# Attention in one slot per pair of heads with the values at its end, and expert weights turned by VectorE and laid out by four transfers

## The chip, the core and the metric

The kernel runs on one core of a Trainium2 chip. A core has five engines that each run their own instruction stream and meet by semaphores: TensorE (PE, matrix products and transposes into the eight PSUM banks of 128 partitions x 512 fp32 numbers), VectorE (DVE), ScalarE (ACT), GpSimd (POOL) and SyncE (SP, which issues transfers). A tensor in on-chip memory has 128 partitions. The metric is the time of one execution on the device, in microseconds; the median of several runs is compared.

## The reference

One transformer block with adaptive layer norms, for a batch of 8 rows of 512 tokens with 128 features. `sa, ca, ga, sb, cb, gb` are shifts, scales and gates made from a small conditioning vector.

```
h = layernorm(x) * (1 + ca) + sa
# attention: 16 heads of 64
q, k, v = h @ Q_w + Q_b, h @ K_w + K_b, h @ V_w + V_b
scores = softmax(where(causal, -1e5, q @ k.T / 8))
x = x + ga * (concat(scores @ v) @ O_w + O_b)
h = layernorm(x) * (1 + cb) + sb
# four rounds over the same 4 experts, F = 512, two of four chosen per token
for r in range(4):
    logits = cur @ Wg[r] + bg[r]
    cw = softmax over the two largest logits, zero for the others
    y[e] = gelu(cur @ W1[e] + b1[e]) @ W2[e] + b2[e]
    cur = cur + sum over e of cw[:, e] * y[e]
x = x + gb * cur            # cur starts as h
```

## The kernel before

**Attention.** A row of the batch is 512 tokens in four tiles of 128 (`TILES`). The 16 heads go in 8 pairs (`PAIRS`); the two heads of a pair stand in partitions 0 to 63 and 64 to 127 of `q_sb` and `k_sb`. A pair takes two steps `u` of the function `step(b, u)`, which each engine has in its own form, and which runs written out for row 0, in a hardware loop for rows 1 to 6, and written out again for row 7. The table `ORDER` sets in which order an engine serves the parts of a step. The parts, for TensorE:

- `scores(b, pair, i)`: query tile i against its 128 (i + 1) keys, for both heads; each head uses 64 rows of the array. They go to banks 2 and 3. `TILE_ORDER` gives tiles 0 and 3 to even steps and 1 and 2 to odd ones.
- `turn(b, u, c)`: one head's probabilities are transposed in three chunks of 4, 3 and 3 tiles, into banks 4 and 5 in turn.
- `items`: one product of a list `ITEMS`, which computes q, k or v of later pairs (split into high and low halves, hence three matmuls of 512 columns, lines 451 to 453), or transposes a normalised row (`h`, `h2`, line 548). Banks 0 and 1 in turn.
- `values(b, pair, part)`: transposed probabilities times v, each head in 64 columns of the array, into bank 6; part 0 (512 columns) in the even step, part 1 (384, 256, 128) in the odd one.
- `project`: the output projection of an earlier pair, added up in bank 7.

Behind a score tile VectorE takes the row minima of the negated scores (`minima`, line 858, which also writes `neg_s`), ScalarE the exponentials into `prob` (line 723), VectorE the reciprocals of the sums (`inverse`, 872), GpSimd multiplies `prob` by them (`normalise`, 1129, four tiles at a time). ScalarE copies the first chunk of four tiles out of PSUM into `pt` (735), VectorE the other two (865). ScalarE evacuates q and v and the values (`att`, 729), VectorE k (842), and GpSimd splits `att` into high and low parts (1136, 1138). Once per row of the batch there are the transposes of `gated` (540), two groups of moments (877 to 885), two normalisations (890) and two modulations (847, 906). Every engine runs its list in order and waits where the next entry isn't ready.

**Experts.** Two rows of the batch go together; a round of eight units (`UNITS`: two rows x four experts) runs 16 times. A unit is 12 products of 512 columns for `hidden` (612 to 614) and 12 for `expert` of the unit before (636 to 638). TensorE computes the logits (`gate`, 597), VectorE turns them into `cw2`, the weight of each expert for each token with tokens in partitions. For the product with `y` they are needed with tokens along the row: TensorE transposes `cw2` (`turn_weights`, 622), ScalarE copies and halves it (`copy_weights`, 790), SyncE writes `cwT` to DRAM (424) and reads each expert's row back into all partitions (`cwb`, 427). `shares` (1023) multiplies with it two units later.

Of the kernel before, what the change touches and what calls it, by code (L numbers as in the profile page):

```python
# [6 lines left out]
ACT = mybir.ActivationFunctionType  # L7
# [15 lines left out]
def adaln_block(nc, ins, out):  # L23
# [30 lines left out]
        [("k", 2, 0), ("v", 3, 0)],  # L54
        [("q", 3, 0)],
        [("k", 3, 0)],
        [("q", 4, 0), ("v", 4, 0)],
        [("k", 4, 0)],
        [("q", 5, 0), ("v", 5, 0)],
        [("k", 5, 0)],  # L60
        [("q", 6, 0), ("v", 6, 0)],
        [("k", 6, 0), ("v", 7, 0)],
        [("q", 7, 0), ("h2", 0, -1)],
        [("k", 7, 0), ("h", 0, 1)],
        [("q", 0, 1)],
        [("k", 0, 1), ("v", 0, 1)],
        [("q", 1, 1), ("v", 1, 1)],
        [("k", 1, 1)],
        [("q", 2, 1), ("v", 2, 1)],
# [3 lines left out]

    ORDER = {
        "pe": (
            [("scores", 0), ("turn", 0), ("turn", 1), ("items", 0), ("scores", 1), ("turn", 2), ("items", 1),
             ("values", 0), ("project", 0)],
            [("scores", 0), ("turn", 0), ("turn", 1), ("items", 0), ("turn", 2), ("scores", 1), ("items", 1),
             ("values", 0)],
        ),  # L80
        "act": (
            [("turn", 0), ("scores", 0), ("items", 0), ("items", 1), ("scores", 1)],
            [("turn", 0), ("scores", 0), ("scores", 1), ("items", 0), ("values", 0), ("items", 1)],
        ),
        "dve": (
            [("scores", 0), ("turn", 1), ("items", 0), ("inverse", 0), ("scores", 1), ("items", 1), ("turn", 2)],
            [("scores", 0), ("turn", 1), ("items", 0), ("inverse", 0), ("scores", 1), ("items", 1), ("turn", 2)],
        ),
# [3 lines left out]
    ACT_ITEMS = ("q", "v")  # L92
    TILE_ORDER = ((0, 3), (1, 2))


    AT = {
        "project6": 0, "project7": 2, "gate": 3, "add": 4, "moments2": 4,
        "root2": 7, "normal2": 7, "moments1": 6, "root1": 7, "normal1": 8,
    }

    FLAT = [(step, item) for step in range(H) for item in ITEMS[step]]
    assert len(FLAT) % 2 == 0
    H_STEP = next(step for step, item in FLAT if item[0] == "h")

# [4 lines left out]
    with ExitStack() as whole:  # L109
# [142 lines left out]
        def bank_of(n):  # L252
            return ps[n % 2]

        def bank_free(eng, n, b):

            back = n - 2
            while True:
                step, (kind, index, rel) = FLAT[back % len(FLAT)]
                row = b + rel + (back // len(FLAT))  # L260
                if there(row):
                    break
                back -= 2
                if back < -2 * len(FLAT):
                    return
            after(eng, act_item[kind] if kind in ACT_ITEMS else dve_item[kind], nth(kind, index, row))

        first = {}
        for n, (step, item) in enumerate(FLAT):
            first.setdefault(step, n)  # L270

        def items(b, u):
            return [(first[u] + i, kind, index, b + rel)
                    for i, (kind, index, rel) in enumerate(ITEMS[u]) if there(b + rel)]

        def scored(b, u):

            pair = u // 2 + 1 + u % 2
            return (b, pair) if pair < PAIRS else (b + 1, pair - PAIRS)

        def scored_before(b, u):

            return scored(b, u - 1) if u else scored(b - 1, H - 1)

        def tile_count(b, pair, i, h):

            half = 0 if i in TILE_ORDER[1] else 1
            return ((b * PAIRS + pair) * 2 + half) * 4 + TILE_ORDER[1 - half].index(i) * 2 + h

        def half_count(b, pair, u):  # L290

            return (b * PAIRS + pair) * 2 + 1 - u % 2

        def weighted(b, u):

            return (b, u // 2 - 1) if u >= 2 else (b - 1, PAIRS - 1)
# [10 lines left out]
        with ExitStack() as ctx:  # L307
# [20 lines left out]
            cw2 = sb(ctx, "cw2", [P, TILES, E])  # L328
            cwT = [sb(ctx, f"cwT{k}", [E, S]) for k in range(ROWS)]
# [11 lines left out]
        pe_cwT = sem("pe_cwT")  # L341
# [5 lines left out]
        act_cwT = sem("act_cwT")  # L347
# [23 lines left out]
        GATE = 11  # L371
# [19 lines left out]
        def _(sp):  # L391
# [57 lines left out]
        def _(pe):  # L449
# [11 lines left out]
            for j in range(6):  # L461
                last = nc.tensor.matmul(ps[3][:, j * B:(j + 1) * B], wmod_raw[:, j * D:(j + 1) * D], siluT, start=True, stop=True)
            last.then_inc(su_pe, 1)

            def item(b, n, kind, index, row):
                bank_free(pe, n, b)
                bank = bank_of(n)
# [13 lines left out]
                if kind in ("h", "h2"):  # L481
                    turn_normal(kind, row, bank)

            def scores(b, pair, i):
                if i == TILE_ORDER[1][0]:
                    for kind in ("q", "k"):
                        after(pe, act_item[kind] if kind in ACT_ITEMS else dve_item[kind], nth(kind, pair, b))
                after(pe, dve_min, tile_count(b, pair, i, 0))
                tok, keys = slice(i * P, (i + 1) * P), slice(0, (i + 1) * P)
                for h in range(2):  # L490
                    half = slice(DH * h, DH * (h + 1))
                    nc.tensor.matmul(ps[2 + h][:, keys], q_sb[pair % 2][half, tok], k_sb[pair % 2][half, keys],  # L492
                                     start=True, stop=True).then_inc(pe_s, 1)

            def values(b, pair, part):
                if part == 0:
                    if pair % (PAIRS // 2) == 0:
                        after(pe, act_item["v"], nth("v", TILES * (pair * 2 // PAIRS) + TILES - 1, b))
                    after(pe, act_pt, (b * PAIRS + pair) * 2 + 2)
                    after(pe, act_att, b * PAIRS + pair)  # L500
                else:
                    after(pe, dve_pt, (b * PAIRS + pair) * 4 + 4)
                for j in ((0,) if part == 0 else (1, 2, 3)):
                    for h in range(2):
                        head = pair * 2 + h
                        v = slice(head % (H // 2) * DH, (head % (H // 2) + 1) * DH)
                        last = nc.tensor.matmul(ps[6][h * DH:(h + 1) * DH, j * P:S], v_sb[head * 2 // H][:, j, v],  # L507
                                                pt[head % 4][:, PT_OFF[j]:PT_OFF[j] + S - j * P],
                                                start=(j == 0), stop=(j == 3))
                if part == 1:  # L510
                    last.then_inc(pe_pv, 1)

            def turn(b, u, c):
                if c == 0:
# [736 lines left out]
```

## Time and profile before

| | us |
|---|---|
| median of 3 runs | 1540.72 (1540.67 to 1541.1) |
| profiled execution | 1541.04 |
| its span | 1539.3 |
| attention, by the timeline | first product at 13.5, first product of the experts at 764.0 |
| TensorE busy | 1495.2 (97%) |
| ScalarE busy | 1073.7 (70%) |
| VectorE busy | 1024.4 (67%) |
| GpSimd busy | 648.4 (42%) |

The span goes from the first to the last instruction that the profiler saw; the execution is 1.7 us longer. The matmul records overlap, since a matmul's record goes on while the next one runs: what one costs is the distance of the starts, or its piece in the chain of waits. Line numbers are those of the kernel before.

### The profile page before, as it was taken

The numbers are of one execution on the slowest core, as the hardware profiler recorded it, in microseconds if no ns is written. First come the engines' busy times: TensorE is split into PE (matmuls) and PEld (weight loads), VectorE is DVE, ScalarE is ACT, GpSimd is POOL, SyncE is SP. The second block draws the span as 40 slices with busy tenths as digits, with TensorE's granted clock in tenths as the row PEclk, the third lists the DMA queues.
The fourth block names the chain that finished last, engine by engine and source line by source line (L and its number), as shares of the span: only waits on it lengthen the run. The fifth ranks groups of instructions, "written<-read, shape, count | busy, mean of one in ns | idle before, by whom it ended". The sixth has DMA issues, their size and how long they took to land.

```text
span 1539.3 us, 28200 instructions
## 1 busy us (share of the span) xinstructions
PE 1495.2 (97%) x7694; PEld 1036.4 (67%) x7694; DVE 1024.4 (67%) x2737; ACT 1073.7 (70%) x2460; POOL 648.4 (42%) x875
## 2 busy tenths in 40 slices
PE   6999999999999999999899999999999999999998
PEld 3555555555555555555478887878878788788886
DVE  4666757666675766766567676666766667767665
ACT  4666666666666666666567877878778787787775
POOL 3554555555555655655523323223232232232332
PEclk9999999999999999999999999999999999999999
DMA  7000000000000000000011111101111011110111
GB/s 175 2 1 1 2 1 0 1 0 0 1 0 1 0 0 1 0 1 1 1 50 34 55 45 46 63 28 55 52 38 62 28 55 55 35 62 32 51 56 42
DMA packets 35623, 43.64 MB, mean 28 GB/s; under 512 B 11285, under 2 KB 16970, under 8 KB 35530
## 3 DMA queue, kind: packets, MB, share of 16 engines
q1 hardware_dynamic: 35386, 42.28, 8.6%
q14 instruction: 69, 0.57, 0.1%
q8 instruction: 24, 0.39, 0.1%
q10 hardware_dynamic: 144, 0.39, 0.1%
HBM read 40.31 MB, written 2.36 MB: 28 GB/s over the span
## 4 chain that ended last, share of the span: by engine, by line
PE 83%; issue 7%; POOL 2%; DVE 2%; ACT 2%; DVEq 0%; POOLq 0%; ACTq 0%
PE bank L492 12%; PE bank L523 10%; PE bank L507 10%; PE bank L636 6%; PE bank L612 6%; PE bank L638 6%; PE bank L637 6%; PE bank L614 6%; PE bank L613 6%; PE bank L451 5%; PE bank L453 4%; PE bank L452 4%; POOL cur L1188 2%; PE bank L597 1%; PE bank L622 1%
## 5 line engine op out<-in xcount | busy, mean ns | idle before, releaser
L1015 DVE TENSOR_TENSOR hid_lo<-bank,hid_hi 128x512 fp32r<-128x512 f32 x512 | 340.8, 688 | 223.9 <-ACT hid_hi L780 215.4
L775 ACT ACTIVATE bank<-bank,biasT 128x512 f32<-128x512 f32 x512 | 340.0, 664 | 169.4 <-PE bank L614 166.9
L1188 POOL TENSOR_TENSOR cur<-cur,share 128x512 f32<-128x512 f32 x128 | 165.0, 1289 | 519.4 <-DVE share L1023 519.2
L723 ACT ACTIVATE prob<-neg_s,negmax 128x256 f32<-128x256 f32 (+3 forms) x512 | 284.0, 558 | 137.4 <-DVE negmax L858 137.3
L858 DVE CUSTOM_DVE_ANT_0 neg_s<-bank,mask 128x256 f32<-128x256 f32 (+3 forms) x512 | 238.2, 490 | 212.8 <-PE bank L492 142.5
L1129 POOL TENSOR_SCALAR prob<-prob,rinv 128x256 f32<-128x256 f32 (+3 forms) x512 | 262.8, 532 | 180.9 <-DVE rinv L872 179.2
L780 ACT CAST hid_hi<-bank 128x512 fp32r<-128x512 f32 x512 | 290.9, 602 | 0.0
L492 PE MATMUL bank<-k_sb,q_sb 64*128 64x256 f32 (+3 forms) x1024 | 209.0, 485 | 6.9 <-DVE negmax L858 6.6
L612 PE MATMUL bank<-cur_hi,w_hi 128*128 128x512 f32 x512 | 204.7, 400 | 9.5 <-DVE hid_lo L1015 7.7
L636 PE MATMUL bank<-hid_hi,w_hi 128*128 128x512 f32 x512 | 204.4, 399 | 1.3 <-DVE share L1023 1.3
L613 PE MATMUL bank<-cur_lo,w_hi 128*128 128x512 f32 x512 | 201.0, 393 | 0.0
L614 PE MATMUL bank<-cur_hi,w_lo 128*128 128x512 f32 x512 | 200.9, 392 | 0.0
L638 PE MATMUL bank<-hid_hi,w_lo 128*128 128x512 f32 x512 | 200.8, 392 | 0.0
L637 PE MATMUL bank<-hid_lo,w_hi 128*128 128x512 f32 x512 | 200.5, 392 | 0.0
L523 PEld LDWEIGHTS bank<-ident,prob 128*128 128x128 f32 x1280 | 140.2, 140 | 88.0 <-issue 55.9
L523 PE MATMUL bank<-ident,prob 128*128 128x128 f32 x1280 | 192.3, 281 | 2.1 <-ACT pt L735 1.4
L507 PE MATMUL bank<-pt,v_sb 128*64 128x512 f32 (+3 forms) x1024 | 166.1, 445 | 0.9 <-ACT att L729 0.9
L865 DVE COPY pt<-bank 128x384 f32<-128x384 f32 x256 | 142.0, 555 | 24.1 <-PE bank L523 20.9
L492 PEld LDWEIGHTS bank<-k_sb,q_sb 64*128 64x128 f32 x1024 | 77.6, 185 | 79.0 <-issue 66.7
L735 ACT COPY pt<-bank 128x512 f32<-128x512 f32 x128 | 75.0, 586 | 68.5 <-PE bank L523 68.5
L612 PEld LDWEIGHTS bank<-cur_hi,w_hi 128*128 128x128 f32 x512 | 96.9, 189 | 30.7 <-DVE hid_lo L1015 5.5
L638 PEld LDWEIGHTS bank<-hid_hi,w_lo 128*128 128x128 f32 x512 | 96.9, 189 | 21.3
(125 smaller groups left out, 1947.7 us busy)
## 6 DMA issues: line engine op xcount, KB each, us to landing
cwb<-expert_weights SPq DMA_DIRECT2D x128, 256.0 KB, 3.7
out_x<-x_sb SPq DMA_DIRECT2D x8, 256.0 KB, 2.3
w_raw<-in_L_ffn_W SPq DMA_DIRECT2D x1, 1024.0 KB, 13.4
prob<-in_L_attn_Q_w SPq DMA_DIRECT2D x1, 512.0 KB, 5.7
prob<-in_L_attn_K_w SPq DMA_DIRECT2D x1, 512.0 KB, 7.4
prob<-in_L_attn_V_w SPq DMA_DIRECT2D x1, 512.0 KB, 4.4
prob<-in_L_attn_O_w SPq DMA_DIRECT2D x1, 512.0 KB, 5.9
expert_weights<-cwT SPq DMA_DIRECT2D x32, 8.0 KB
```

Of the source, the lines that this page charges most:

```text
L492: nc.tensor.matmul(ps[2 + h][:, keys], q_sb[pair % 2][half, tok], k_sb[pair % 2][half, keys], start=True, stop=True).then_inc(pe_s, 1)
L507: last = nc.tensor.matmul(ps[6][h * DH:(h + 1) * DH, j * P:S], v_sb[head * 2 // H][:, j, v], pt[head % 4][:, PT_OFF[j]:PT_OFF[j] + S - j * P],
L523: last = nc.tensor.transpose(bank[:, z * P:(z + 1) * P], prob[:, u % 4, col:col + P], ident[:, :])
L612: nc.tensor.matmul(ps[c][:, :], w1_hi[:, e, w], cur_hi[k][:, :], start=True, stop=False)
L613: nc.tensor.matmul(ps[c][:, :], w1_hi[:, e, w], cur_lo[k][:, :], start=False, stop=False)
L614: nc.tensor.matmul(ps[c][:, :], w1_lo[:, e, w], cur_hi[k][:, :], start=False, stop=True).then_inc(pe_hid, 1)
L636: last = nc.tensor.matmul(y[:, :], w2_hi[:, e, c, :], hid_hi[n % 2][:, c, :], start=(c == 0), stop=False)
L637: last = nc.tensor.matmul(y[:, :], w2_hi[:, e, c, :], hid_lo[n % 2][:, c, :], start=False, stop=False)
L638: last = nc.tensor.matmul(y[:, :], w2_lo[:, e, c, :], hid_hi[n % 2][:, c, :], start=False, stop=(c == FC - 1))
L775: nc.scalar.activation(ps[c][:, :], ps[c][:, :], ACT.Gelu_apprx_tanh, bias=biasT[:, b1:b1 + 1]).then_inc(act_hid, 1)
L780: nc.scalar.copy(hid_hi[n % 2][:, c, :], ps[c][:, :]).then_inc(act_hi, 1)
L1015: nc.vector.tensor_tensor(hid_lo[n % 2][:, c, :], ps[c][:, :], hid_hi[n % 2][:, c, :].bitcast(F32), ALU.subtract).then_inc(dve_lo, 1)
```

## The change

**In attention** a pair of heads takes one slot instead of two steps. TensorE's list for a slot has the scores of tiles 1 and 2 first, then the ten transposes of one head, the scores of tiles 0 and 3, the ten of the other head, all items of the slot (mostly q, k and one v), the projection, and all four sizes of values as one piece at the end. The values of a slot belong to the pair whose transposes stood in the slot before. Banks are given out anew: tiles 0 and 1 of the scores use banks 0 and 1, tiles 2 and 3 banks 2 and 3, the items the same four, the three chunks of a head banks 4, 5 and 6, and the values bank 4.  VectorE's work that comes once per row is gathered at places inside slots 2, 3, 4 and 5.

**Among the experts** the transposes on TensorE and ScalarE's copy are gone. VectorE transposes `cw2`, now 128 x 32, in blocks of 32 x 32; the factor 0.5 goes into `chosen`. The result has the 128 tokens of a tile in four groups of 32 partitions, so SyncE writes it to DRAM with four transfers of 16 rows of 32 numbers.

```diff
     ORDER = {
-        "pe": (
-            [("scores", 0), ("turn", 0), ("turn", 1), ("items", 0), ("scores", 1), ("turn", 2), ("items", 1),
-             ("values", 0), ("project", 0)],
-            [("scores", 0), ("turn", 0), ("turn", 1), ("items", 0), ("turn", 2), ("scores", 1), ("items", 1),
-             ("values", 0)],
-        ),
...
+        "pe": [("scores", 1), ("scores", 2), ("turn", 0), ("turn", 1), ("turn", 2), ("scores", 0), ("scores", 3),
+               ("turn", 3), ("turn", 4), ("turn", 5), ("items", 0), ("project", 0), ("rows", 0), ("values", 0)],
+        "act": [("scores", 1), ("turn", 0), ("scores", 2), ("scores", 0), ("scores", 3), ("turn", 3), ("items", 0),
+                ("values", 0)],
+        "dve": [("rows", 0), ("scores", 1), ("scores", 2), ("turn", 1), ("turn", 2), ("scores", 0), ("scores", 3),
+                ("turn", 4), ("inverse", 0), ("rows", 1), ("turn", 5), ("items", 0), ("rows", 2), ("inverse", 1)],
+        "pool": [("rows", 0), ("split", 0), ("inverse", 0), ("inverse", 1)],
     }
...
-    TILE_ORDER = ((0, 3), (1, 2))
+    TILE_ORDER = (1, 2, 0, 3)
+    H_SLOT = 6
...
+            def values(b, s):
+                row, pair = weighted(b, s)
...
+                if there(b):
+                    after(pe, act_pt, b * H + 2 * s + 2)
...
+                for j in range(TILES):
                     for h in range(2):
...
+                        last = nc.tensor.matmul(ps[4][h * DH:(h + 1) * DH, j * P:S], v_sb[head * 2 // H][:, j, v],
...
             def turn(b, u, c):
-                if c == 0:
+                if u % 2 == 0 and c == 0:
                     after(pe, pool_prob, (b * PAIRS + u // 2) * 2 + 2)
-                if c == 2:
-                    after(pe, act_pt, b * H + u + 1)
+                    after(pe, act_att, b * PAIRS + u // 2 - 1)
+                elif c == 0:
+                    after(pe, act_pt, b * H + u)
                 else:
-                    after(pe, dve_pt, (b * H + u) * 2 + c - 1)
-                bank = ps[4 + (u * 3 + c) % 2]
+                    after(pe, dve_pt, (b * H + u - 1) * 2 + c)
...
+            def rows_(b, s, i):
+                if (s, i) == (2, 0) and there(b - 1):
                     gate_attention(b - 1)
+                if (s, i) == (2, 1) and there(b - 1):
                     add_attention(b - 1)
+                if (s, i) == (3, 0) and there(b - 1):
                     after(dve, dve_x1, b)
                     moments(b - 1, bn2, mv2, ve2, dve_bn2, dve_ve2)
+                if (s, i) == (3, 0) and there(b + 1):
+                    moments(b + 1, bn1, mv1, ve1, dve_bn1, dve_ve1)
+                if (s, i) == (4, 1) and there(b - 1):
                     normalise(b - 1, norm2, mv2, rstd2, pool_rstd2, dve_norm2)
+                if (s, i) == (4, 1) and there(b + 1):
                     normalise(b + 1, norm1, mv1, rstd1, pool_rstd1, dve_norm1)
+                if (s, i) == (4, 2) and there(b - 1):
+                    modulate2(b - 1, ps[3])
+                if (s, i) == (5, 2) and there(b + 1):
+                    modulate1(b + 1)
...
             def spread(k, q):
-                sp.wait_ge(act_cwT, q * ROWS + k + 1)
-                sp.dma_start(cw_dram[k], cwT[k][:, :]).then_inc(cw_out, 16)
-                sp.wait_ge(cw_out, (q * ROWS + k) * 16 + 16)
+                sp.wait_ge(dve_gate, (q * ROWS + k) * GATE + GATE)
+                for g in range(TILES):
+                    sp.dma_start(cw_dram[k].rearrange("e (t g x) -> g t e x", g=TILES, x=32)[g],
+                                 cwT[k][32 * g:32 * g + TILES * E, :]).then_inc(cw_out, 16)
+                sp.wait_ge(cw_out, (q * ROWS + k) * (16 * TILES) + 16 * TILES)
...
-                    if e == 1 and c == 1:
-                        turn_weights(n, q)
...
             def weights(n, q):
                 dve.wait_ge(act_tanh, q * ROWS + n // E + 1)
...
+                dve.wait_ge(dve_gate, done * GATE + GATE - 1)
+                after(dve, cw_out, (done - 1) * (16 * TILES))
+                nc.vector.transpose(cwT[n // E][:, :], cw2[:, :]).then_inc(dve_gate, 1)
```

TensorE's list in row 0, where values begin (an even and an odd step). Before, line 492 is scores, 523 transposes of `prob`, 451 to 453 items, 507 values:

```order
L523 MATMUL bank<-ident,prob 128x128 x3
L492 MATMUL bank<-k_sb,q_sb 128x384 x2
L451 MATMUL bank<-wv_hi,h_hi 128x512
L452 MATMUL bank<-wv_lo,h_hi 128x512
L453 MATMUL bank<-wv_hi,h_lo 128x512
L507 MATMUL bank<-pt,v_sb 64x384 x2
L507 MATMUL bank<-pt,v_sb 64x256 x2
L507 MATMUL bank<-pt,v_sb 64x128 x2
L492 MATMUL bank<-k_sb,q_sb 128x128 x2
L523 MATMUL bank<-ident,prob 128x128 x7
L451 MATMUL bank<-h_hi,wk_hi 128x512
```

After (458 scores, 489 transposes, 403 to 405 items, 474 values):

```order
L474 MATMUL bank<-pt,v_sb 64x512 x2
L474 MATMUL bank<-pt,v_sb 64x384 x2
L474 MATMUL bank<-pt,v_sb 64x256 x2
L474 MATMUL bank<-pt,v_sb 64x128 x2
L458 MATMUL bank<-k_sb,q_sb 128x256 x2
L458 MATMUL bank<-k_sb,q_sb 128x384 x2
L489 MATMUL bank<-ident,prob 128x128 x10
L458 MATMUL bank<-k_sb,q_sb 128x128 x2
L458 MATMUL bank<-k_sb,q_sb 128x512 x2
L489 MATMUL bank<-ident,prob 128x128 x10
L403 MATMUL bank<-h_hi,wq_hi 128x512
```

Scores of two tiles now stand together twice per pair, the values stand in one piece right ahead of them, and the transposes stand in tens.

VectorE's list behind the scores of 512 keys, before (858 minima, 865 copy of a chunk, 842 key copy, 872 reciprocal):

```order
L865 COPY pt<-bank 128x384
L842 TENSOR_SCALAR k_sb<-bank,biasT 128x512
L872 RECIPROCAL rinv<-sums 128x2x2
L858 ISA neg_s,negmax<-bank,mask 128x512
L858 ISA negmax 128x1
L858 ISA neg_s,negmax<-bank,mask 128x512
L858 ISA negmax 128x1
L865 COPY pt<-bank 128x384
```

After (793, 800, 778 and 806 are the same four):

```order
L793 ISA neg_s,negmax<-bank,mask 128x512
L793 ISA negmax 128x1
L793 ISA neg_s,negmax<-bank,mask 128x512
L793 ISA negmax 128x1
L800 COPY pt<-bank 128x384
L806 RECIPROCAL rinv<-sums 128x2x2
L800 COPY pt<-bank 128x384
L778 TENSOR_SCALAR k_sb<-bank,biasT 128x512
L806 RECIPROCAL rinv<-sums 128x2x2
```

Before, a reciprocal follows a key copy ahead of the scores of 512; now the key copy and both reciprocals of the pair stand behind the minima of all four tiles, the second reciprocal last.

VectorE among the experts after the change (951 makes the weights, 955 transposes them in blocks, 959 makes the low part of `hidden`):

```order
L945 SCALAR_TENSOR_TENSOR gap<-pair_sum,logit 128x16
L1033 TENSOR_TENSOR w_lo<-w_raw,w_hi 128x512 x2
L959 TENSOR_TENSOR hid_lo<-bank,hid_hi 128x512 x3
L951 SCALAR_TENSOR_TENSOR cw<-th,chosen 128x16
L955 STREAM_TRANSPOSE cwT<-cw 128x32
L959 TENSOR_TENSOR hid_lo<-bank,hid_hi 128x512 x5
```

The block transpose stands right behind the weights, one unit ahead of the place where TensorE transposed them.

## Rows read from the trace of the kernel before

**Rows 1.** The page, busy time of each engine, its share of the span, instructions.

```profile
PE 1495.2 (97%) x7694; PEld 1036.4 (67%) x7694; DVE 1024.4 (67%) x2737; ACT 1073.7 (70%) x2460; POOL 648.4 (42%) x875
```

**Rows 2.** Stretch table, 100 to 700 us: busy us (instructions), granted clock, DMA share, GB/s.

```profile
100.00:700.00 600.00, 597.40 (x3426) 334.71 (x3424) 398.45 (x1389) 386.32 (x1109) 334.89 (x544) 1.00 0.00 1
```

**Rows 3.** Instructions of line 540, the transposes of `gated`, with first and last start.

```profile
L540 PE MATMUL bank<-ident,gated x32: 271/273/332, 143.9 to 783.8; 128*128 128x128 f32 x32
```

**Rows 4.** Chain of waits, 402 to 415 us: start us, us, what.

```profile
403.22 0.63 PE bank L492 x4
403.85 0.91 PE bank L523 x7
...
405.46 0.33 PE bank L523 x3
405.79 0.84 PE bank L492 x4
406.63 1.45 PE bank L507 x12
408.08 0.42 PE bank L492 x4
...
410.12 1.06 PE bank L492 x4
411.18 0.48 PE bank L523 x3
411.65 1.01 PE bank L507 x4
412.66 0.43 PE bank L451
413.09 0.23 PE bank L452
```

**Rows 5.** Timeline, attention: start us, us, engine, line, instruction, idle before it.

```profile
404.03 0.42 DVE L858 CUSTOM_DVE_ANT_0 neg_s<-bank,mask 128x256 f32<-128x256 f32 x1 [1.94 <-PE bank L492]
...
404.47 0.59 ACT L735 COPY pt<-bank 128x512 f32<-128x512 f32 x1 [1.12 <-PE bank L523]
...
404.96 0.51 ACT L723 ACTIVATE prob<-neg_s,negmax 128x256 f32<-128x256 f32 x1
...
410.07 0.62 POOL L1136 TENSOR_SCALAR att_hi<-att 128x512 fp32r<-128x512 f32 x1 [2.26 <-ACT att L729]
410.15 0.75 DVE L842 TENSOR_SCALAR k_sb<-bank,biasT 128x512 f32<-128x512 f32 x1
...
412.02 2.06 POOL L1129 TENSOR_SCALAR prob<-prob,rinv 128x256 f32<-128x256 f32 x4
...
436.20 0.86 DVE L877 BATCH_NORM_STATS2 bn<-x_sb 128x6 f32 x4
...
437.98 0.42 DVE L858 CUSTOM_DVE_ANT_0 neg_s<-bank,mask 128x256 f32<-128x256 f32 x1 [0.19 <-issue]
...
441.67 1.10 DVE L890 TENSOR_SCALAR norm<-x_sb,mv,rstd 128x128 f32 x4
...
755.31 0.65 PE L507 MATMUL bank<-pt,v_sb 128*64 128x512 f32 x2 [0.88 <-ACT att L729]
```

**Rows 6.** Timeline of VectorE and TensorE at a turn of the row loop.

```profile
489.98 0.29 DVE L858 CUSTOM_DVE_ANT_0 neg_s<-bank,mask 128x128 f32<-128x128 f32 x1 [2.41 <-issue]
...
490.75 1.13 PE L492 MATMUL bank<-k_sb,q_sb 64*128 64x512 f32 x4 [0.50 <-DVE negmax L858]
```

**Rows 7.** Chain of waits among the experts.

```profile
870.98 0.44 PE bank L622 x4
```

**Rows 8.** Timeline of VectorE among the experts.

```profile
869.91 0.17 DVE L1010 SCALAR_TENSOR_TENSOR cw<-th,chosen 128x16 f32<-128x16 f32 x1
```

**Rows 9.** Waits of TensorE and SyncE: us in total, times, longest.

```profile
PE bank L597 <- POOL cur_lo L1182: 4.3, 3, 1.4
...
SPq L427 <- DMA expert_weights<-cwT: 33.3, 32, 1.1
```

More of the change, by code:

```diff
@@ L250, in nth, with items, bank_of, scored @@
             return b * per_row + index + 1
[L252 to L283, printed above, removed]
-        def tile_count(b, pair, i, h):
[L287 to L296, printed above, removed]
+        def items(b, s):
+            return [(kind, index, b + rel) for kind, index, rel in ITEMS[s] if there(b + rel)]
+        def bank_of(kind, index):
+            return {"q": 0, "k": 1, "v": 3 if index == 1 else 2, "h": 3, "h2": 3}[kind]
+        def scored(b, s):
+            return (b, s + 1) if s + 1 < PAIRS else (b + 1, 0)
+        def weighted(b, s):
+            return (b, s - 1) if s else (b - 1, PAIRS - 1)
+        def projected(b, s):
+            return (b, s - 2) if s >= 2 else (b - 1, PAIRS + s - 2)
+        def tile_count(b, pair, i, h):
+            return (b * PAIRS + pair) * 8 + TILE_ORDER.index(i) * 2 + h
         ROWS = 2
@@ L582, in _ @@
+            step(-1, 5)
+            pe.wait_ge(ld_bias, 16 * 6)
+            nc.tensor.transpose(ps[4][:, 0:NROWS], rows, ident[0:NROWS, 0:NROWS]).then_inc(su_pe, 1)
+            for s in (6, 7):
+                step(-1, s)
+            for s in range(PAIRS):
+                step(0, s)
             with pe.Fori(1, B - 1) as b:
-                for u in range(H):
-                    step(b, u)
-            for u in range(H):
-                step(B - 1, u)
+                for s in range(PAIRS):
+                    step(b, s)
@@ L587, in _ @@
+            for s in range(PAIRS):
+                step(B - 1, s)
             step(B, 0)
-            step(B, 1)
             def gate(k, r, q):
@@ L932, in step @@
-                if u == AT["normal1"] and there(b + 1):
+                if (s, i) == (4, 1) and there(b + 1):
                     normalise(b + 1, norm1, mv1, rstd1, pool_rstd1, dve_norm1)
+                if (s, i) == (4, 2) and there(b - 1):
+                    modulate2(b - 1, ps[3])
+                if (s, i) == (5, 2) and there(b + 1):
+                    modulate1(b + 1)
+            def step(b, s):
+                for part, i in ORDER["dve"]:
+                    if part == "scores" and there(scored(b, s)[0]):
+                        minima(*scored(b, s), i)
+                    if part == "turn" and there(b):
+                        turned(b, 2 * s + i // 3, i % 3)
+                    if part == "inverse" and there(scored(b, s)[0]):
+                        inverse(*scored(b, s), i)
+                    if part == "items":
+                        for kind, index, row in items(b, s):
+                            if kind == "k":
+                                key(index, row)
+                    if part == "rows":
+                        rows_(b, s, i)
```

382 lines of the change are left out of this document (153 added, 229 removed), and 8 rows, old and new, of the table ITEMS.

## Prediction

> **What bounds the kernel now.** I read the page first: TensorE is busy for 97% of the span, no other engine for more than 70% [rows 1]. The stretch table shows that this is no average over unlike stages: from 100 to 700 us, inside attention, TensorE is busy for 597.4 of 600 us at a granted clock of 1.00, with 398 us of work on VectorE beside it [rows 2]. So TensorE is the bound, and an edit is worth what it takes off TensorE's own stream, unless it makes TensorE wait.
>
> A row of the batch is one set of transposes of `gated`: eight sets from 143.9 to 783.8 us [rows 3], so a row takes 639.9 / 7 = 91.4 us and a pair of heads 11.4 us.
>
> Then I read the chain of waits over one pair [rows 4], because there TensorE's order is changed. Here the reader is to see that the same work costs more at a border. Scores (64 rows of the array per head) and values (64 columns per head) use the array in parts; products and transposes use it whole. I call an unbroken stretch of scores and values a run. Ten transposes stand there as 7 and 3: three behind a product take 0.33 us, three behind scores 0.48, so 0.15 more. The projection's first product behind values takes 0.43 us, its second 0.23, so 0.20 more. Within a run nothing is added: scores over 384 keys, values (12 passes) and scores over 128 keys take 0.84, 1.45 and 0.42 with no piece between. So **a run costs 0.15 us with transposes behind it and 0.20 with a product behind it**.
>
> **The change, part by part.**
>
> *Order in attention.* This pair has the runs scores 256; scores 384, values, scores 128; scores 512; values 512. Three at 0.15 and one at 0.20 are 0.65 us. In six of eight pairs a value item or the transposes of `norm` stand between scores 384 and the values: a fifth run, 0.85 (by 0.20). Mean 0.80 us. After, a slot has two runs, values with scores 256 and 384, and scores 128 with 512, both with transposes behind: 0.30 us. Saved: 0.50 us per pair.
>
> *Values in one piece.* Now they stand as 1.01 us (512 columns) and 1.45 (384, 256, 128) [rows 4]. Two passes, both heads in parallel, at 0.83 ns a column (two cycles of 2.4 GHz) are 0.85 us for 512 and 1.28 for the other three together; the rest is 0.16 and 0.17. No row shows all four joined, so the bounds of the gain are 0 and 0.16; I take 0.15, since the three sizes that are joined carry the rest only once.
>
> Together 0.65 us per pair; 64 pairs: **41.6 us less**. The number of matmuls in attention stays.
>
> *New waits.* I lay one slot out from the rows (us from its start): scores 256 and 384 (0.63, 0.84) to 1.48, ten transposes (0.91 + 0.33) to 2.72, scores 128 and 512 (0.42, 1.06) to 4.20, ten transposes to 5.44, three items of 3 x 0.23 to 7.5, projection to 8.2, values (1.01 + 1.45 - 0.15) to 10.5; with the row's own transposes 10.7 on average. Against it [rows 5]:
> - The second ten transposes need ScalarE's copy of the first chunk. VectorE starts a minimum 0.81 after scores 256 begin (403.22 to 404.03) and takes 0.42 and its read-out; two exponentials of 0.51 follow from 1.35, the copy (0.59) ends at 3.0. TensorE asks at 4.20: slack 1.2.
> - Scores 512 need the minima of tile 2: 0.81 + 2 x 0.42 + 2 x 0.5 (estimated from the 0.42) = 2.7, asked at 3.14: slack 0.4.
> - The next slot's transposes need both halves that GpSimd normalises (2.06 each). The second reciprocal stands behind the key copy (0.75, from 7.0) and is done at 7.95; the first reciprocal comes behind the last minimum and a chunk copy, at about 6.4, so the first half runs from 6.5 to 8.6 and the second to 10.6. TensorE asks at 10.7 + 1.48 = 12.2: slack 1.6.
> - They also need bank 4 back: 755.31 shows this wait, 0.88 us behind the end of values. 11.4 against 12.2: slack 0.8.
>
> Two places per row fall short. In slot 3 two groups of moments stand ahead of the minima, 1.8 us each (436.20 to 437.98): from 7.95 they last to 11.55, with waits between them to some 12, so the minima begin about 0.5 late where the slack is 0.4: 0.1 us. In slot 4 two normalisations (1.10 each), a chunk copy (0.55), the key copy (0.75) and the modulation of `h2` (0.8, nearest to the 0.75) stand ahead of the second reciprocal: 6.5 + 2.2 + 0.55 + 0.75 + 0.8 = 10.8; GpSimd ends at 12.9, asked at 12.4: 0.5 us. Eight rows: **5 us more**.
>
> *A wait that goes.* VectorE stands 2.41 us at each turn of the row loop, and TensorE behind it 0.50 [rows 6]. After, the turn falls between 7.95 and the next minimum at 11.6, where VectorE has nothing to do. Six turns: **3 us less**.
>
> *Expert weights.* Four transposes of TensorE go, 0.44 us [rows 7], 32 times: **14.1 us less**. ScalarE loses its copy; VectorE gets a 128x32 block transpose, which the trace doesn't have: between 0.17 (128x16 elementwise) [rows 8] and 0.75 (128x512) [rows 5], nearest the first. It lies on an engine that is 67% busy, beside products of TensorE, so I cost it at nothing; uncovered it would be 32 times its price, 24 us at most. Four transfers replace one. SyncE waits 33.3 / 32 = 1.04 us for that one now [rows 9]. The weights can leave right behind the instruction at 869.91, not after transposes that end at 871.42 and a copy [rows 7, 8], while the share that needs them comes two experts (2 x 24 x 0.23 = 11 us) later: hidden. One part comes back. Three gates wait for `cur_lo`, 4.3 us in all [rows 9], on a chain that started before the removed transposes, so TensorE arrives 0.44 earlier and waits that much more: **1.3 us more**.
>
> *Start and end.* The first products wait for `h_lo` as before, and behind the last scores of 512 the same chain of transposes, values, copy, split and projection leads to the experts. I take 0, within 3 either way.
>
> Sum: -41.6 + 5 - 3 - 14.1 + 1.3 = -52.4, against the profiled execution's 1541.0 us: 1488.6, **1489**. The median of the runs is 1540.7, 0.3 from it.
>
> **A page weighed.** Values run straight into scores 128 in the trace (406.63 + 1.45 = 408.08, [rows 4]), though the one divides the array by columns and the other by rows. The Trainium skill, "TensorEngine Tiling (Array Packing)", Key Properties, says that changing the tiling mode, not just the tile, drains TensorE. By that the join of values and scores would be a border too, 0.15 us for each of 64 pairs, 1498 us. The row does not agree, so this is 3 in 100.
>
> **Rivals.**
> - *Small waits in every slot* (1498 to 1530). ScalarE and VectorE now serve bursts of four score tiles, and one late copy passes on. 0.3 us per slot is 19 us: 1508. For it: four hand-overs per slot with slacks from 0.4 us up, from durations in another order. Against: no engine beside TensorE is over 70% busy. 27 in 100, the case of the page above in it.
> - *VectorE or the transfers late among the experts*: the 14.1 us don't show, 1503. Against: 11 us of room, 1.04 us of transfer. The Trainium skill, "DMA: Bandwidth & Descriptors", names 512 B as the least size for full rate; the new pieces have 128 B. 5 in 100.
> - *Slower.* GpSimd's second half is late. If the split (410.07 to 412.02, 1.95 us) and both halves (4.1) queued behind the second reciprocal at 7.95, they would end at 14.0, 1.8 us after TensorE asks: 64 x 1.8 = 115 us, 1604. It decides once that end passes 13.0, since 0.82 us of wait per pair uses up the 52 us. For it: this reciprocal stands last in VectorE's slot. Against: the first half and the split don't wait for it. 5 in 100.
> - *No change*: the border's price comes back inside the longer runs, and waits take the rest. 3 in 100.
> - *More than forecast* (below 1478): the waits at start and end go too. 8 in 100.
>
> **Numbers.** The forecast's own case, 1478 to 1498: 52 in 100. The range of 8 in 10 is 1474 to 1516: it leaves out the slower case, no change, the upper part of the small waits (9) and the lower tail (3). 0.2% (3 us) is about what a measurement of this kernel can tell from no change. Faster 0.92, same 0.03, slower 0.05.
>
> **What would show it.** A row from one set of `gated` transposes to the next: 86 us instead of 91.4. In the chain, two pieces with 0.15 per pair, values of about 2.3 us. TensorE busy over 99% from 100 to 700 us, with waits for `pt` or `prob` of under 1 us per row. A round of eight experts shorter by 0.88 us. Wrong would be: waits for the chunk copies or for `prob` in each slot; shares that wait for a transfer; a gap where values and scores join.

## The result, and the profile after

The changed kernel takes 1462.1 us (median of 4 runs, 1461.76 to 1463.45) against 1540.91 of the kernel before (1540.67 to 1543.34): a ratio of 0.9487, with a 95% interval of 0.947 to 0.9503. 78.8 us are gone where 52.4 were forecast. The direction was right, and the time lies below the stated range (1474 to 1516). The profiled execution took 1461.95 us, its span 1460.2.

The page of the changed kernel, busy time of each engine, answers to [rows 1]:

```profile
PE 1410.8 (97%) x7566; PEld 1050.8 (72%) x7566; DVE 1014.8 (69%) x2770; ACT 1057.2 (72%) x2428; POOL 650.8 (45%) x875
```

TensorE has 128 matmuls less (the four transposes, 32 times), yet 84.4 us less of busy time. So most of what is gone went with instructions that are all still there. The other engines do what they did.

The stretch table for 100 to 650 us of the changed kernel (TensorE's busy time stands first, the granted clock third from the end) answers to [rows 2]:

```profile
100.00:650.00 550.00, 542.88 (x3446) 356.10 (x3442) 387.89 (x1401) 384.05 (x1113) 336.84 (x547) 1.00 0.00 1
```

TensorE is busy for 98.7% of it, where the prediction asked for over 99%, and at the full clock as before. The instructions of the `gated` transposes and of the first product among the experts, with first and last start, answer to [rows 3]:

```profile
L506 PE MATMUL bank<-ident,gated x32: 270/272/273, 129.6 to 717.5; 128*128 128x128 f32 x32
...
L576 PE MATMUL bank<-cur_hi,w_hi x512: 389/389/765, 698.1 to 1445.5; 128*128 128x512 f32 x171
```

and of the kernel before:

```profile
L612 PE MATMUL bank<-cur_hi,w_hi x512: 387/389/768, 764.0 to 1524.6; 128*128 128x512 f32 x171
```

A row of the batch takes (717.5 - 129.6) / 7 = 84.0 us, was 91.4 and was forecast at 86. Attention ends 65.9 us earlier (764.0 to 698.1; forecast 39.6). From there to the end of the span it was 775.3 us and is 762.1, 13.2 less (forecast 12.8). **The whole surprise lies in attention.**

The chain of waits over a pair of the changed kernel, from the middle of one slot to the middle of the next, answers to [rows 4]. L458 is scores, L489 transposes of `prob`, L474 values:

```profile
412.15 1.31 PE bank L489 x10
413.46 1.28 PE bank L458 x8
414.75 1.24 PE bank L489 x10
...
418.51 2.30 PE bank L474 x16
420.81 1.28 PE bank L458 x8
422.09 1.24 PE bank L489 x10
423.33 1.31 PE bank L458 x8
```

All four sizes of values take 2.30 us, as forecast, and ten transposes behind scores 1.24, which is 10 x 0.109 + 0.15. The scores are what was not forecast. Alone, 256 and 384 keys take 0.63 and 0.84 [rows 4], which is 1.47; as one piece they take 1.28. For 128 and 512 it is 0.42 + 1.06 = 1.48, and again 1.28 (413.46; the 1.31 at 423.33 holds a small wait). A pair is 0.40 us shorter there, and 64 pairs are 25.6 us, where attention gave 26.3 more than was forecast (65.9 against 39.6). That the two come so near is partly luck: other terms were off as well and nearly cancel, as the account below shows.

The chain ahead of the transposes in slot 5, and TensorE's timeline there (last column: idle before, and what ended it):

```profile
404.98 2.55 DVE norm L824 x7
...
408.30 0.74 DVE k_sb L778
409.03 0.72 DVE cur_all L840
409.75 0.10 DVE rinv L806
...
410.04 0.44 POOL prob L1074 x2
...
411.05 1.06 POOL prob L1074 x2
```

```profile
409.62 1.35 PE L458 MATMUL bank<-k_sb,q_sb 64*128 64x256 f32 x8
412.15 1.09 PE L489 MATMUL bank<-ident,prob 128*128 128x128 f32 x8 [1.19 <-POOL prob L1074]
```

This is the stall in slot 4 that was forecast, by the chain that was forecast (both normalisations, the key copy, the modulation, the second reciprocal, GpSimd's half), but it is 1.2 us per row and not 0.5. The waits of the changed kernel (us in total, times, longest), first for it, then those that answer to [rows 9]:

```profile
PE bank L489 <- POOL prob L1074: 11.2, 9, 1.5
...
PE bank L561 <- POOL cur_lo L1132: 4.3, 3, 1.4
```

```profile
SPq L379 <- DMA expert_weights<-cwT: 32.0, 32, 1.1
```

Of the nine waits for `prob`, two stand in row 0, where the timeline has

```profile
28.58 1.31 PE L489 MATMUL bank<-ident,prob 128*128 128x128 f32 x10 [1.52 <-POOL prob L1074]
...
37.57 1.31 PE L489 MATMUL bank<-ident,prob 128*128 128x128 f32 x10 [1.47 <-POOL prob L1074]
```

so the other seven are 11.2 - 3.0 = 8.2 us, 1.17 each. The gates wait for `cur_lo` exactly as they did, and SyncE waits 1.00 us for its four transfers where it waited 1.04 for the one.

### The profile page after: what moved, and what is told of

The parts are those of the page before. It is cut to its first block, busy times and chain, and to the rows that moved or that the text cites. A ratio compares the mean times of both kernels' runs of the same rounds, so it can differ in the third digit from the quotient of the medians.

```text
span 1460.2 us, 27925 instructions
## 1 busy us (share of the span) xinstructions
PE 1410.8 (97%) x7566; PEld 1050.8 (72%) x7566; DVE 1014.8 (69%) x2770; ACT 1057.2 (72%) x2428; POOL 650.8 (45%) x875
## 4 chain that ended last, share of the span: by engine, by line
PE 80%; issue 8%; DVE 4%; POOL 4%; ACT 2%; SPq 0%; DMA 0%; DVEq 0%; POOLq 0%; ACTq 0%
PE bank L489 10%; PE bank L458 10%; PE bank L474 9%; PE bank L591 7%; PE bank L576 7%; PE bank L578 6%; PE bank L577 6%; PE bank L593 6%; PE bank L592 6%; PE bank L405 4%; PE bank L403 4%; PE bank L404 4%; POOL cur L1138 2%; POOL prob L1074 1%; PE bank L561 1%
## 5 line engine op out<-in xcount | busy, mean ns | idle before, releaser
L793 DVE CUSTOM_DVE_ANT_0 neg_s<-bank,mask 128x256 f32<-128x256 f32 (+3 forms) x512 | 231.2, 488 | 170.6 <-PE bank L458 133.2
L727 ACT CAST hid_hi<-bank 128x512 fp32r<-128x512 f32 x512 | 294.5, 612 | 0.0
L489 PEld LDWEIGHTS bank<-ident,prob 128*128 128x128 f32 x1280 | 137.7, 141 | 94.4 <-issue 63.7
L489 PE MATMUL bank<-ident,prob 128*128 128x128 f32 x1280 | 168.0, 278 | 11.2 <-POOL prob L1074 11.2
L458 PE MATMUL bank<-k_sb,q_sb 64*128 64x256 f32 (+3 forms) x1024 | 174.6, 459 | 1.9 <-ACT q_sb L655 1.0
L679 ACT ACTIVATE att<-bank,biasT 128x512 f32<-128x512 f32 x64 | 44.0, 687 | 161.5 <-PE bank L474 161.5
L474 PE MATMUL bank<-pt,v_sb 128*64 128x512 f32 (+3 forms) x1024 | 153.2, 441 | 1.0 <-ACT pt L684 1.0
L800 DVE COPY pt<-bank 128x384 f32<-128x384 f32 x256 | 134.5, 547 | 13.2 <-PE bank L489 13.2
L474 PEld LDWEIGHTS bank<-pt,v_sb 128*64 128x64 f32 x1024 | 68.1, 137 | 91.3 <-issue 80.6
L578 PEld LDWEIGHTS bank<-cur_hi,w_lo 128*128 128x128 f32 x512 | 97.8, 191 | 20.8
## 6 DMA issues: line engine op xcount, KB each, us to landing
w_raw<-in_L_ffn_W SPq DMA_DIRECT2D x1, 1024.0 KB, 12.4
```

The lines of the kernel that those rows point to most:

```text
L458: nc.tensor.matmul(ps[2 * (i // 2) + h][:, keys], q_sb[pair % 2][half, tok], k_sb[pair % 2][half, keys], start=True, stop=True).then_inc(p ...
L474: last = nc.tensor.matmul(ps[4][h * DH:(h + 1) * DH, j * P:S], v_sb[head * 2 // H][:, j, v], pt[head % 4][:, PT_OFF[j]:PT_OFF[j] + S - j * P],
L489: last = nc.tensor.transpose(ps[4 + c][:, z * P:(z + 1) * P], prob[:, u % 4, col:col + P], ident[:, :])
L578: nc.tensor.matmul(ps[c][:, :], w1_lo[:, e, w], cur_hi[k][:, :], start=False, stop=True).then_inc(pe_hid, 1)
L727: nc.scalar.copy(hid_hi[n % 2][:, c, :], ps[c][:, :]).then_inc(act_hi, 1)
```

## Experiments

The times of the kernel before beside these runs were 1541.42 to 1542.16 us. Each diff is against the changed kernel, unless it says otherwise.

**1 and 2. One part alone.** The first kernel has attention of before and the changed experts; the second has the changed attention and the experts of before.

> The attention of the kernel before with the experts of the changed one. If the unforeseen 26 us lie in attention, this part alone is worth what was forecast or what its rounds show (0.93 us per round of eight): 13 to 15 us less, about 1527 us. If they came from the experts (shorter queues, no ScalarE copy), it is worth 30 to 40 us, about 1505.

Measured 1527.05 us (1526.33 to 1531.1), ratio 0.9902 (0.9886 to 0.9919): 14.7 us less.

> The attention of the changed kernel with the experts of the one before. Gain in attention: about 65 us less than the kernel before, 1475. Gain in the experts: about 1501, the forecast's 40 us for attention.

Measured 1477.06 us (1476.82 to 1477.37), ratio 0.958 (0.9564 to 0.9596): 64.7 us less. Together 79.4, against 78.8 for both: the parts add up and do not touch each other. The experts are as forecast; what is left to explain is attention.

**3. Scores apart again.** No two score tiles stand together; each has transposes behind it:

```diff
-        "pe": [("scores", 1), ("scores", 2), ("turn", 0), ("turn", 1), ("turn", 2), ("scores", 0), ("scores", 3),
-               ("turn", 3), ("turn", 4), ("turn", 5), ("items", 0), ("project", 0), ("rows", 0), ("values", 0)],
+        "pe": [("scores", 1), ("turn", 0), ("scores", 2), ("turn", 1), ("turn", 2), ("scores", 0), ("turn", 3),
+               ("scores", 3), ("turn", 4), ("turn", 5), ("items", 0), ("project", 0), ("rows", 0), ("values", 0)],
```

> The changed kernel, but with a chunk of transposes between the two score tiles of each run: TensorE's list is scores 1, turn 0, scores 2, turns 1 and 2, scores 0, turn 3, scores 3, turns 4 and 5. Theory A (a run of scores carries 0.20 us of its own once, however many tiles stand in it): two joins undone cost 2 x (0.15 + 0.20) = 0.70 us per pair, 45 us, 1507. Theory B (only the border with the transposes costs, 0.15 each, as the prediction had it, and the rest came from waits that are gone): 2 x 0.15 x 64 = 19 us, 1481.

Measured 1541.98 us (1540.84 to 1544.55), ratio 1.0 (0.9991 to 1.001): 80 us above the changed kernel, and more than either theory gave. One slot in its chain:

```profile
426.05 0.70 ACT att L679
...
426.88 0.63 PE bank L489 x4
427.51 0.84 PE bank L458 x4
428.36 0.81 PE bank L489 x6
...
429.60 0.42 PE bank L458 x4
430.02 0.59 PE bank L489 x4
430.61 1.06 PE bank L458 x4
431.67 0.81 PE bank L489 x6
```

Every score tile has its full 0.84, 0.42 or 1.06 again, and every group of transposes carries 0.15 to 0.19 over 0.109 each. But the chain also leaves TensorE: the first transposes now stand right behind scores 256 and need bank 4, which holds the values until ScalarE has copied them (0.70). A row takes 93.1 us by its `gated` transposes, 9.1 more. Two borders more per pair at 0.35 are 5.6 of it, which leaves 3.5. The waits account for most of that: TensorE waits 11.3 us for `att` (44 times), which it did not before, and 22.8 us for `prob` instead of 11.2, together 22.9 us or 2.9 a row. The prices fit, but with the waits in it the total proves nothing. So the next runs add a border and move nothing.

**4. A border inside each run of scores, and its control.** One spare transpose of 128 columns between the two score tiles of each run (the output is the same; the bank is overwritten by the scores):

```diff
                     after(pe, dve_min, tile_count(row, pair, i, 0) - 2)
+                if i in (2, 3):
+                    nc.tensor.transpose(ps[2 * (i // 2)][:, 0:P], ident[:, :], ident[:, :])
```

> The changed kernel with one needless transpose (128 columns, overwritten at once) between the two score tiles of each run, two per pair, so that nothing else changes its place. The transposes themselves take 0.109 us each. Theory A (each run of scores carries 0.20 us of its own once): 2 x (0.109 + 0.15 + 0.20) = 0.92 us per pair, 59 us, 1521. Theory B (only the border with the transposes, 0.15): 0.52 us per pair, 33 us, 1495.

Measured 1514.12 us (1512.25 to 1515.84), ratio 0.982 (0.9803 to 0.9836): 52 us above the changed kernel. The control has the same two transposes per pair where no mode changes, next to other transposes:

```diff
                     after(pe, dve_pt, (b * H + u - 1) * 2 + c)
+                if c == 0:
+                    nc.tensor.transpose(ps[4][:, 0:P], ident[:, :], ident[:, :])
```

> The changed kernel with the same two needless transposes per pair, but each ahead of ten transposes, where there is a border already. Both theories: 2 x 0.109 = 0.22 us per pair, 14 us, 1476. It shows what the transposes themselves cost with the waits of this schedule.

Measured 1475.05 us (1473.19 to 1477.24), ratio 0.9559 (0.9543 to 0.9575): 13 us, which is 128 x 0.10. So the place of the spare transposes costs 39 us more than the transposes, where theory A has 45 (59 - 14) and theory B 19 (33 - 14). The chain of the kernel with a border in each run (L460 scores, L456 the spare transpose):

```profile
418.23 0.63 PE bank L460 x4
418.86 0.26 PE bank L456
419.12 0.84 PE bank L460 x4
419.97 1.24 PE bank L491 x10
421.21 0.42 PE bank L460 x4
421.63 0.26 PE bank L456
421.89 1.06 PE bank L460 x4
```

The run of 1.28 has become 0.63 + 0.26 + 0.84 = 1.73, 0.45 more: 0.11 is the transpose, 0.15 what it pays behind scores, 0.19 what the second tile now pays itself. Two per pair, 64 pairs: 58 us. A row went from 84.0 to (770.7 - 138.4) / 7 = 90.3 us, 6.3 more where two borders per pair would be 7.2. A part of it fell into the stall of slot 4: the waits for `prob` are 7.6 us in all, 11.2 in the changed kernel and 10.3 in the control. A theory in which a border costs only the 0.15 of the prediction (33 us) is out.

**5. The same transpose between values and scores.** Here the two theories on the join speak apart: if values and scores 256 share a run, a transpose between them opens a border; if their join is a border already, it adds little beside itself.

```diff
                     after(pe, dve_min, tile_count(row, pair, i, 0) - 2)
+                if i in (1,):
+                    nc.tensor.transpose(ps[2 * (i // 2)][:, 0:P], ident[:, :], ident[:, :])
```

> The changed kernel with one needless transpose per pair between the values and the scores behind them. If values and scores are two modes, so that the border is paid at their join already (what the skill page says), the transpose costs itself and a second border: 0.109 + 0.15 = 0.26 us per pair, 17 us, 1479. If they share a run, as the prediction took it, it also costs the run's own 0.20: 0.46 us per pair, 29 us, 1491.

Measured 1478.95 us (1475.69 to 1479.91), ratio 0.9585 (0.9568 to 0.9602): 17 us above the changed kernel. In its chain:

```profile
431.09 0.26 PE bank L456
431.35 1.28 PE bank L460 x8
```

The scores behind the spare transpose take the 1.28 that they took directly behind values. The added 0.26 is the transpose (0.11) with the price of leaving (0.15). So values do not spare the scores behind them anything: a run ends where values meet scores, and what a tile pays at the start of a run it pays there too. The price of leaving is not seen at this join: it comes only with the spare transpose. The chain before has the same on the values' side: the three sizes take 1.45 us behind scores (406.63) and 1.45 behind a product (417.88).

**6. Values in two pieces.** Values of 512 stand ahead of the projection, the other three sizes behind it:

```diff
-               ("turn", 3), ("turn", 4), ("turn", 5), ("items", 0), ("project", 0), ("rows", 0), ("values", 0)],
+               ("turn", 3), ("turn", 4), ("turn", 5), ("items", 0), ("values", 0), ("project", 0), ("rows", 0), ("values", 1)],
...
-                for j in range(TILES):
+                for j in ((0,) if part == 0 else (1, 2, 3)):
```

> The changed kernel with the projection between the values' 512 columns and their other three sizes. The prediction's prices: 0.20 us for one more border with a product behind it and 0.15 for values that carry their rest twice: 0.35 us per pair, 22 us, 1484. If joining the values brought nothing, 0.20 alone: 1475.

Measured 1488.58 us (1486.3 to 1492.88), ratio 0.9663 (0.9641 to 0.9685): 26.5 us above the changed kernel. Its chain (L477 values):

```profile
455.88 1.01 PE bank L477 x4
456.89 0.43 PE bank L403
457.32 0.23 PE bank L404
...
457.78 1.45 PE bank L477 x12
```

1.01 + 1.45 is 0.16 more than the 2.30 of one piece, and the product behind values takes 0.43 where it takes 0.23 elsewhere: 0.36 per pair, 23 us. That is the prediction's 0.20 and 0.15, and it is how a border between values and a product is priced. The rest, some 3 us, are most likely waits: those for `pt` rise from 1.0 to 4.4 us and those for `prob` from 11.2 to 13.2, while those for `att_lo` fall from 3.0 to 1.1.

**7. The stall of slot 4.** Three orders of VectorE's list. In the first the second reciprocal of each slot moves up to right behind the last chunk copy, and both normalisations of slot 4 stand behind it:

```diff
-                ("turn", 4), ("inverse", 0), ("rows", 1), ("turn", 5), ("items", 0), ("rows", 2), ("inverse", 1)],
+                ("turn", 4), ("inverse", 0), ("rows", 1), ("turn", 5), ("inverse", 1), ("rows", 3), ("items", 0),
+                ("rows", 2)],
...
-                if (s, i) == (4, 1) and there(b - 1):
+                if (s, i) == (4, 3) and there(b - 1):
                     normalise(b - 1, norm2, mv2, rstd2, pool_rstd2, dve_norm2)
-                if (s, i) == (4, 1) and there(b + 1):
+                if (s, i) == (4, 3) and there(b + 1):
```

> The changed kernel, but VectorE does the second reciprocal before the key copy and before the two normalisations of slot 4, which move behind it. If TensorE's wait of about 1.46 us per row ahead of slot 5 (1.67 instead of 0.2 between scores and transposes) comes from the late second reciprocal, it goes: 8 x 1.46 = 11.7 us less, 1450. If the key copy and the modulation of h2, now last, are late for the next slot's scores instead, the wait only changes its place: 1458 to 1463.

Measured 1461.86 us (1459.93 to 1464.17), ratio 0.9483 (0.9467 to 0.9499): no gain. The time is the one expected for a wait that only changes its place, but the place is one that the expectation did not name:

```profile
407.36 1.65 DVE norm L825 x3
...
409.15 0.63 PE bank L515 x4
```

The normalised row comes late for its own transposes (L515), which stand ahead of values. TensorE's waits for `prob` fall from 11.2 to 3.7 us, and those for `norm` rise from 2.1 to 6.1. In the second order only the normalisation of the next row (`norm1`, needed later) stays behind the reciprocal; the other is back in its old place:

```diff
                     normalise(b - 1, norm2, mv2, rstd2, pool_rstd2, dve_norm2)
-                if (s, i) == (4, 1) and there(b + 1):
+                if (s, i) == (4, 3) and there(b + 1):
```

> The changed kernel, but VectorE does the second reciprocal ahead of the key copy, and of slot 4's two normalisations only the first (for h2, which TensorE asks for soonest) stays ahead of it; the second comes behind. If TensorE's 1.25 us of wait per row at the end of scores in slot 5 comes from that late reciprocal, and the wait for norm2 that appeared when both normalisations were moved is gone too: 8 x 1.25 = 10 us less, 1452. If something else is late in its place: 1459 to 1463.

Measured 1459.36 us (1456.3 to 1459.54), ratio 0.9455 (0.9439 to 0.947). The same place in its chain:

```profile
406.21 2.31 PE bank L475 x16
408.52 1.50 PE bank L459 x8
```

The chain stays on TensorE through slot 5; of the stall 0.22 us is left (1.50 where 1.28 is due). A row takes (714.6 - 131.5) / 7 = 83.3 us, 0.7 less, but the first `gated` transposes start at 131.5 and not 129.6. The third order therefore moves the reciprocal up in slot 4 alone (the text recorded for it has other figures for a row, 82.70 and 83.70; by the `gated` transposes it is 83.3 and 84.0):

```diff
+                    if part == "inverse" and i == (1 if s == 4 else 2) and there(scored(b, s)[0]):
+                        inverse(*scored(b, s), 1)
```

> As e8, but the second reciprocal is moved ahead of the key copy in slot 4 alone. In e8 a row of the loop took 82.70 instead of 83.70 us, 8 us in all, and the kernel gained only 3 us, since its first and last rows took some 2 and 1.3 us longer. If the early reciprocal in the other slots costs that at the ends, this gives 1454; if the ends lengthen for another reason, 1459.

Measured 1456.74 us (1456.4 to 1459.48), ratio 0.9457 (0.9443 to 0.9472): the lowest median, 5.4 us under the changed kernel. It does not tell the second and the third order apart: their ratios to the kernel before are 0.9455 and 0.9457, with intervals that overlap. Nor does it decide between its two expectations. Its first `gated` transposes start at 132.2 us, later still, and its timeline shows where the start lengthens:

```profile
29.64 2.39 PE L490 MATMUL bank<-ident,prob 128*128 128x128 f32 x10 [1.50 <-POOL prob L1077]
```

In the changed kernel these ten took 1.31 us (at 28.58). The granted clock from 22 to 33 us is 0.84 here, 0.84 in the second order, 0.86 in the first, and 1.00 in the changed kernel. No new order is needed for this. The control of experiment 4 has 0.85 in the same 11 us, and experiment 2 shows it with the attention of the changed kernel itself: its clock is 0.86 from 33 to 45 us, its second group of transposes took 2.29 us instead of 1.31, and its first `gated` transposes start at 131.5 as well:

```profile
37.79 2.29 PE L489 MATMUL bank<-ident,prob 128*128 128x128 f32 x10 [1.47 <-POOL prob L1086]
```

So some 2 us at the start come and go with the clock from one execution to the next. That is most of what the second order seemed to lose there; its gain in the loop is 7 x 0.7 = 5 us.

## Why the prediction was wrong

**The step that failed** is the term for order in attention, 0.50 us per pair. It took all of a border's price to be what stands on the far side of it: 0.15 on transposes behind, 0.20 on a product behind. The step "Within a run nothing is added" read 0.42 for scores 128 behind values as the bare cost of that tile. But 128 columns in two passes at 0.83 ns are 0.21; the other half of that 0.42 was the price of entering. All four sizes carry it: 0.63, 0.84, 0.42 and 1.06 are each 0.20 to 0.21 above their columns. The prediction did this very sum for values, where it gave 0.16 and 0.17 and a gain of 0.15 for joining them, and not for scores, whose tiles the change also joins. Done there, two joins per pair give 0.40 us and 64 pairs 25.6: the term is 0.90 us per pair and not 0.50, and order and values together are 67.2 us in place of 41.6. Experiment 4 shows the term on the chip: with the joins cut by a spare transpose and nothing moved, 39 us over the control come back, 44 by the chain (58 less the control's 14 for the transposes themselves), of which the entry of the second tiles is 64 x 2 x 0.19 = 24.

**The page.** The prediction weighed what the Trainium skill, "TensorEngine Tiling (Array Packing)", Key Properties, says, that a change of the tiling mode and not just of the tile drains TensorE, and held it against the row, at 3 in 100. Experiment 5 agrees with the page: the join of values and scores is a border, since a transpose put into it adds no second entry. That the array drains there is the page's account of it; the runs show the price and its place. What was wrong with 1498 us was to add its price on top: both kernels have these joins, and the durations read from the rows contained it.

**The stall in slot 4** was named with its place and chain but taken at 0.5 us (5 us with slot 3); it is 1.19 us at 412.15, 8.2 us in seven rows. The lay-out had TensorE ask 10.7 + 1.48 after the slot's start; with both runs of the slot at 1.28 and the next run too it asks 0.6 earlier, and 0.5 + 0.6 is 1.1. So the failed step reached this term as well. The timeline bears it out; the slot starts with the first line, and the second is GpSimd's second half:

```profile
399.04 1.35 PE L458 MATMUL bank<-k_sb,q_sb 64*128 64x256 f32 x8
...
410.04 2.06 POOL L1074 TENSOR_SCALAR prob<-prob,rinv 128x128 f32<-128x128 f32 x4 [2.71 <-DVE rinv L806]
```

GpSimd ends 13.1 us after the start of the slot, where 12.9 was forecast. TensorE asks at 412.15 - 1.19 = 410.96, 11.9 after it, where the lay-out had 12.4. So of the 0.7 us more, 0.5 are TensorE's earlier asking and 0.2 GpSimd's later end. Experiment 7 shows that the wait hangs on VectorE's place for the second reciprocal and the normalisations: moved up, the reciprocal takes the waits for `prob` from 11.2 to 3.7 us.

**Confirmed.** The border prices of 0.15 and 0.20 (experiment 6: 0.36 per pair where 0.35 was due). Values in one piece, 2.30 us where "about 2.3" was forecast. The experts: 32 x 0.44 us gone, 14.7 us in experiment 1; the block transpose takes 0.21 us,

```profile
707.88 0.21 DVE L955 STREAM_TRANSPOSE cwT<-cw 128x32 f32<-128x32 f32 x1
```

nearest the 0.17 to which it was likened. The Trainium skill, "DMA: Bandwidth & Descriptors", names 512 B as the least transfer for full rate; four transfers of 128-byte pieces were no slower here, at 2 KB each (1.00 us against 1.04).

**Not borne out.** The 1.3 us of longer waits for `cur_lo` did not come: 4.3, 3, 1.4 before and after. The likely reason is that this chain is fed by shares of TensorE's own products, so it moved up with them; no run tests that.

**The account of attention.** VectorE's standstill at the turn of the loop was forecast to give 3 us back. The waits of TensorE for the minima, before and (second fence) after:

```profile
PE bank L492 <- DVE negmax L858: 6.6, 10, 1.6
```

```profile
PE bank L458 <- DVE negmax L793: 0.7, 1, 0.7
```

Five of the ten, 4.1 us, stood in row 0 before, so 2.5 are those of the turns. 67.2 from order, values and joined scores, less 8.2 of waits, plus 2.5, is 61.5; 65.9 were measured. The start gives most of the rest. The stretch from 22 to 33 us, before and after (granted clock third from the end):

```profile
22.00:33.00 11.00, 8.21 (x25) 3.44 (x25) 4.57 (x20) 5.71 (x19) 4.11 (x8) 0.69 0.50 140
```

```profile
22.00:33.00 11.00, 8.71 (x53) 5.57 (x50) 7.32 (x26) 8.31 (x28) 4.10 (x8) 1.00 0.47 122
```

Before, TensorE ran part of these 11 us at 1.2 GHz, after it had stood 0.40 us for minima (to 22.18) and 0.94 us for ScalarE's copy of q (to 23.61). In the changed kernel it stood 0.73 and 0.77 us (to 21.50 and 25.68), with nine products between, and 1.52 (to 28.58), and kept 2.4 GHz. 6.8 of the 11 us at the lower level give 0.69, and while TensorE works for 75% of them that is up to 2.5 us of lost work. The prediction took the start as 0 within 3. This part is luck in some measure: the same attention, profiled again in experiment 2, lost clock (0.86 from 33 to 45 us) and reached its first `gated` transposes 1.9 us later, and the attention of before, in experiment 1, reached them at 145.7 instead of 143.9. Some 2 us of the account stay without a name, no more than these differences.

**Rivals.** Small waits in every slot did not come: past row 0 the waits for `prob` are the seven of slot 4. GpSimd's second half was late once per row, and not in each slot. Among the experts nothing came late: the 14.1 us show. The time fell below 1478, which had 8 in 100, and below the range, but not for the reason given for that case: the start gave some 4 us at most, the joined scores 25.6. Two of the signs failed with it: TensorE was busy 98.7% and not over 99%, and the waits for `prob` are 1.2 us per row and not under 1.

## What to carry to other kernels

When like work is grouped, price an instruction as columns times pass time plus a rest, and ask of every rest whether it is paid per instruction or per run; a rest found on one kind of tile is to be looked for on all. A duration that a trace shows is only the bare cost where the same instruction is also seen behind one of its own kind. And a gain on the engine that is the bound makes it ask earlier: slacks are worked out with the new durations, not the old.

## What the runs showed of the hardware

- Entering a run of tiles that use 64 rows or columns of the array costs about 0.20 us (scores) or 0.16 (values), once per run; leaving it costs 0.15 with small transposes behind, 0.20 with a product behind. A second tile in the same mode pays neither (1.28 us for 640 columns in two passes, of which 1.07 are columns).
- Going from values (64 columns) to scores (64 rows) costs the entry again (experiment 5), though the chain shows no gap there.
- A needless 128-column transpose among others costs 0.10 us, between two score tiles 0.45.
- In experiment 3, which splits two runs of scores, the new waits for `att` and `prob` cost 2.9 us a row, beside 5.6 in borders: what an order for TensorE gives by one can be lost by the other.
- The granted clock in the first 45 us differs between executions of the same attention: from 33 to 45 us it was 1.00 in the changed kernel and 0.86 in experiment 2, whose first `gated` transposes came 1.9 us later.
